# Eight row and output buffers in the expert tiles, numbers read six ahead, sums on GpSimd and two buffers of split rows in the tail, new orders of work

### Which function is being tuned?

```python
x = x + mixer(layernorm(x))     # state-space mixer: projection, convolution of 4 taps, SiLU, chunked scan,
                                # gate, RMS norm, output projection
# experts(layernorm(x)), 4096 rows of 256:
y = _swiglu(xf, sw1, sw2, sw3)                      # shared expert, 352 hidden
scores = jax.nn.softmax(xf @ gate_w, axis=-1)       # 8 experts
weights, indices = jax.lax.top_k(scores, 2)
cw = zeros(N, E).at[arange(N)[:, None], indices].add(weights)
for e in range(8):
    y = y + cw[:, e:e + 1] * _swiglu(xf, rw1[e], rw2[e], rw3[e])   # 176 hidden each
x = x + y
```

### What does the change do?

The row buffers `xs` and the output buffers `yo` of the tiles go from four to eight, and GpSimd reads destination and weight of a tile six tiles ahead of its scatter where it read them two ahead. In the tail, the split rows `xt_h`, `xt_l` get a second pair of buffers, in the freed expert weights; for the five sets of the tail GpSimd adds the picked outputs to `x1` ahead of VectorE's last addition (`finish`); for the three early sets VectorE adds them (`complete`); stores of the tail go out in halves; the first product of the tail is put among the last tiles. Buffers of products alternate by `turn` over the sets. The scatter of set 5's second choice moves from the mixer into the gap. All lists of the order of work are new.

```diff
         ORDER = {
-            "PE": "B3 Y2 M0 B4 G0 O0 A3 T1 K0 B5 Y3 S0 A0+ O1 E0 S1 T2 X0+ O2 R1 A1+ S2 T3 Y0+ S3 A2+ Z0+ "
-                   "O3 Z1+ Z2+ Z3+ T0+ B0+ B1+ Y1+ B2+",
...
+            "PE": "A2 Z1 Z2 Z3 T0 B0 Y1 B1 O0 B2 Y2 M0 T1 A3 B3 O1 G0 B4 B5 K0 T2 Y3 S0 A0+ O2 E0 R1 S1 X0+ "
+                   "S2 Y0+ S3 A1+ T3 Z0+ O3",
...
+                    if kind == "U" and j and m == NS - 3:
+                        continue
...
+        DEEP = 8
...
-        xs = stage[:, 0:4 * W].rearrange("p (b d) -> p b d", b=4)
-        yo = stage[:, 4 * W:4 * (W + DM)].rearrange("p (b d) -> p b d", b=4)
+        xs = stage[:, 0:DEEP * W].rearrange("p (b d) -> p b d", b=DEEP)
+        yo = stage[:, DEEP * W:DEEP * (W + DM)].rearrange("p (b d) -> p b d", b=DEEP)
...
+        LATER_LOADS = {16 + 8 * k: EARLY + k for k in range(3) if EARLY + k < NS - 1}
+        Y_ORDER = [3, 4, 0, 5, 1, 6, 2, 7]
...
-            "PE": "H00 H01 H02 M D00 K D01 H10 H11 R H12 D02 H20 D10 N D11 H21 D12 H22 D20 D21 D22",
...
+            "PE": "H00 H01 H02 D00 M K H10 H11 D01 R H12 D02 H20 N D10 H21 D11 H22 D12 D20 D21 D22",
+            "ACT": "X0 W0 S00 S01 W1 G00 S02 X1 Q M G01 G02 R W2 S10 S11 G10 X2 S12 W3 S20 G11 S21 G12 G20 "
+                   "S22 G21 W4 G22 X3",
...
-            "POOL": "P C U60 U61 U70 U71",
+            "POOL": "U51 U60 P C U61 U70 U71",
...
+            "PE": "H31 H32 D30 H40 H41 H42 D31 D32 H50 H51 D40 D41 D42 H52 H60 H61 D50 D51 H62 D52 H70 D60 "
+                   "H71 D61 D62 H72 D70 D71 D72",
...
+            "POOL": "C3 C4 C5 C6 C7",
...
+        def turn(i, j):
+            return (i * SB + j + EARLY + 1) % 2
+        def xts(i):
+            if i < EARLY or (i - EARLY) % 2 == 0:
+                return xt_h, xt_l
+            return [flat3(w)[:, 4 * CH * DM:4 * CH * DM + KD * TOK].rearrange("p (k n) -> p k n", k=KD)
+                    for w in (wr_h, wr_l)]
...
             def load_tile(t):
-                if t >= 4:
-                    need(sp, t_x_ps, t - 4, 1)
-                    need(sp, dest_ready, t - 4, 2)
+                if t >= DEEP:
+                    need(sp, t_x_ps, t - DEEP, 1)
+                    need(sp, dest_ready, t - DEEP, 2)
...
+            for i in range(EARLY, NS):
+                for b in range(2):
+                    need(sp, part_ready, i, b + 1)
+                    half = slice(2 * b, 2 * b + 2)
+                    sp.dma_start(out_v[SHARED[i], :, half], x1[SHARED[i]][:, half]).then_inc(stored.handle, 16)
...
                 if t >= 2:
                     tile_d(t - 2)
+                if t == TILES - 1:
+                    hidden(EARLY, 0)
...
-                need(act, h3_ps, i - 1, SB)
+                need(act, h3_ps, i - 1 if i <= EARLY else i - 2, SB)
...
             def finish(i):
...
+                if i >= EARLY:
+                    need(dve, combined, i - EARLY, 2)
...
+            def combine(i):
+                m = SHARED[i]
...
+                pool.wait_ge(rows_in[i].handle, y_loaded(i))
+                for k in range(2):
+                    if k:
+                        need(pool, combined, i - EARLY, 1)
+                    sig(G.tensor_tensor(flat(x1[m]), flat(x1[m]), flat(yb[i][:, k]), ALU.add), combined)
...
-            for t in range(2):
+            for t in range(6):
                 read_rows(t)
             for t in range(TILES):
-                if t + 2 < TILES:
-                    read_rows(t + 2)
+                if t + 6 < TILES:
+                    read_rows(t + 6)
                 scatter_tile(t)
+
+            play(TAIL["POOL"], {"C": combine})
```

More of the change, by code:

```diff
@@ L568, in mixer @@
         ORDER = {
[8 rows of a table removed]
+            "PE": "A2 Z1 Z2 Z3 T0 B0 Y1 B1 O0 B2 Y2 M0 T1 A3 B3 O1 G0 B4 B5 K0 T2 Y3 S0 A0+ O2 E0 R1 S1 X0+ "
+                   "S2 Y0+ S3 A1+ T3 Z0+ O3",
+            "ACT": "Z1 Z2 Z3 D0 B0 T0 B1 B2 Q0 O0 M0 T1 A3 B3 G0 O1 B4 N0 B5 T2 R0 C0 S0 A0+ E0 O2 S1 S2 X0+ "
+                   "S3 T3 A1+ Z0+ O3 A2+",
+            "DVE": "X0 Y0 A1 T0 A2 P0 D0 N0 B0 Y1 B1 Q0 T1 B2 Y2 A3 B3 G0 T2 B4 K0 B5 R0 Y3 R1 A0+ T3 R2 L0+",
+            "POOL": "I0 P0 T0 W1 Y2 I1 D0 W2 T1 I2 A3 O0 I3 V0 I4 Y3 O1 I5 B0+ T2 W3 Y0+ A0+ O2 U0 T3 W0+ A1+ "
+                   "O3 L0+ Y1+ U1 A2+",
         }
@@ L1317, in experts @@
         padded = sem("padded")
-        xs_in = [sem(f"xs_in{k}") for k in range(4)]
-        yo_stored = [sem(f"yo_stored{k}") for k in range(4)]
+        rows_in = [sem(f"rows_in{k}") for k in range(DEEP)]
+        yo_stored = [sem(f"yo_stored{k}") for k in range(DEEP)]
         t_x_ps = sem("t_x_ps")
@@ L1331, in experts @@
         t_yo = sem("t_yo")
-        y_in = [sem(f"y_in{k}") for k in range(NS)]
         combined = sem("combined", 2)
+        completed = sem("completed", 2)
         stored = sem("stored", 16)
         EARLY = 3
+        LATER_LOADS = {16 + 8 * k: EARLY + k for k in range(3) if EARLY + k < NS - 1}
+        Y_ORDER = [3, 4, 0, 5, 1, 6, 2, 7]
         SHARED = [6, 0, 1, 2, 3, 4, 5, 7]
@@ L1370, in raw, with y_loaded, flat3 @@
                 .rearrange("p (k n) -> p k n", k=KD)
+        def y_loaded(i):
+            return 16 * ((TILES - 1 - i) // DEEP + 1) + 32
+        def turn(i, j):
[5 more added lines that the diff above has]
+                    for w in (wr_h, wr_l)]
+        def flat3(w):
+            return w[:, :, :, :].rearrange("p m b n -> p (m b n)")
         def loads_until(m):
@@ L1419, in load_x1, with load_raw @@
             def load_x1(m):
+                m = SHARED[m]
                 sp.dma_start(x1[m], x1_d[m]).then_inc(x1_in[m].handle, 16)
-            def load_raw(m):
-                i = SHARED.index(m)
+            def load_raw(i):
+                m = SHARED[i]
                 if i >= 3:
@@ L1429, in load_tile @@
             def load_tile(t):
-                if t >= 4:
-                    need(sp, t_x_ps, t - 4, 1)
-                    need(sp, dest_ready, t - 4, 2)
+                if t >= DEEP:
+                    need(sp, t_x_ps, t - DEEP, 1)
+                    need(sp, dest_ready, t - DEEP, 2)
                 row = sp.value_load(tab[t:t + 1, 0:1], min_val=0, max_val=ROWS - P)
-                sp.dma_start(xs[:, t % 4, :], xs_d[bass.ds(row, P), :]).then_inc(xs_in[t % 4].handle, 16)
+                sp.dma_start(xs[:, t % DEEP, :], xs_d[bass.ds(row, P), :]).then_inc(rows_in[t % DEEP].handle, 16)
             def load_y(i):
                 for k in range(2):
[L1438 to L1442, removed]
+                    sp.dma_start(yb[i][:, k], y_of[SHARED[i], :, k]).then_inc(rows_in[i].handle, 16)
             load_weights(1)
@@ L1449, in _ @@
             conv_done(sp, 0)
-            load_raw(0)
             load_raw(1)
-            load_x1(0)
+            load_raw(2)
             load_x1(1)
+            load_x1(2)
             load_weights(3)
             load_weights(4)
-            load_raw(2)
-            load_x1(2)
+            for i in range(3, EARLY + 1):
+                load_raw(i)
+                if i < EARLY:
+                    load_x1(i)
             sp.wait_ge(consts.handle, 1)
@@ L1468, in _, with up @@
             conv_done(sp, 4)
-            for t in range(4):
+            for t in range(TILES):
                 load_tile(t)
[L1471 to L1479, removed]
-                load_y(i)
[L1481 to L1485, removed]
+                if t in LATER_LOADS:
+                    load_x1(LATER_LOADS[t])
+                    if LATER_LOADS[t] > EARLY:
+                        load_raw(LATER_LOADS[t])
+            for k in range(DEEP):
+                sp.wait_ge(yo_stored[k].handle, 16 * ((TILES - 1 - k) // DEEP + 1))
+            for i in Y_ORDER:
+                load_y(i)
+            for i in range(EARLY + 3, NS - 1):
+                load_x1(i)
+                load_raw(i)
+            for i in range(EARLY):
+                need(sp, completed, i, 2)
+                sp.dma_start(out_v[SHARED[i]], x1[SHARED[i]]).then_inc(stored.handle, 16)
+            for i in range(EARLY, NS):
[3 more added lines that the diff above has]
+                    sp.dma_start(out_v[SHARED[i], :, half], x1[SHARED[i]][:, half]).then_inc(stored.handle, 16)
+            sp.wait_ge(stored.handle, 16 * (EARLY + 2 * (NS - EARLY)))
         @block.tensor
         def _(pe):
-            def up(out, wh, wl, j):
+            def up(out, wh, wl, i, j):
+                th, tl = xts(i)
                 for k in range(KD):
                     cols = slice(k * P, (k + 1) * P)
-                    last = product(nc, out, wh[:, j, cols], wl[:, j, cols], xt_h[:, k, :], xt_l[:, k, :],
+                    last = product(nc, out, wh[:, j, cols], wl[:, j, cols], th[:, k, :], tl[:, k, :],
                                    k == 0, k == KD - 1)
@@ L1507, in hidden @@
                     pe.wait_ge(wl_ready.handle, 3)
[L1508 to L1511, removed]
+                need(pe, silu_ready, i, j - 1)
                 if i == EARLY and j < 2:
```

(72 more changed lines are left out.)

### Where does the old version spend its time?

One profiled execution on the slowest core, in us unless ns is written; L12 is line 12 of the kernel. 1 busy time (PEld: TensorE's weight loads), 2 busy tenths in 40 slices (PEclk: granted clock), 3 DMA queues, 4 the chain that ended last, 5 costly groups with the idle time before them and its releaser, 6 DMA issues. The chain is left out here.

```text
span 821.8 us, 14072 instructions
## 1 busy us (share of the span) xinstructions
PE 710.2 (86%) x4102; PEld 600.8 (73%) x4102; DVE 564.1 (69%) x1157; ACT 401.7 (49%) x892; POOL 424.9 (52%) x790
## 2 busy tenths in 40 slices
PE   3658899999899999999997863988999999988796
PEld 2537688787787877878776642878888889877585
DVE  5345987878879789797887444775656666655466
ACT  4564567765667665667653214733333333323221
POOL 3311755838477876787765665342545555540000
PEclk9888999999899998999988785998999999999999
DMA  5000001130120211200200006732434433339203
GB/s 194 26 1 1 0 27 52 52 110 1 59 98 8 96 53 52 100 30 28 77 27 27 27 33 257 186 105 85 131 112 144 127 116 103 110 93 416 87 27 103
DMA packets 39656, 69.41 MB, mean 84 GB/s; under 512 B 5405, under 2 KB 29342, under 8 KB 39328
## 3 DMA queue, kind: packets, MB, share of 16 engines
q1 hardware_dynamic: 33104, 51.60, 19.1%
q0 software_dynamic: 6480, 16.92, 5.7%
HBM read 39.91 MB, written 29.51 MB: 84 GB/s over the span
## 5 line engine op out<-in xcount | busy, mean ns | idle before, releaser
L1840 POOL DMA_INDIRECT picked_outputs<-stage,dest x71 | 70.0, 985 | 84.9 <-DVE stage L1798 80.2
L994 DVE SCALAR_TENSOR_TENSOR acc<-bank,vecs,acc 128x509 f32<-128x509 f32 x144 | 106.7, 746 | 9.9 <-ACT acc L888 6.2
L802 PEld LDWEIGHTS bank<-xdt,mix 128*128 128x128 f32 x512 | 65.0, 199 | 17.3 <-issue 17.0
L368 POOL DMA_INDIRECT sorted_tokens<-xn,slot x64 | 65.5, 1024 | 19.3 <-issue 14.6
L1675 ACT ACTIVATE sv<-ebank 128x176 f32<-128x176 f32 x71 | 22.5, 317 | 96.4 <-PE ebank L1565 96.4
L97 PE MATMUL ebank<-xt_h,ws_l 128*128 128x512 f32 x96 | 42.0, 437 | 30.3 <-DVE ws_l L1710 18.2
L817 PE MATMUL bank<-wo_n,yt 128*128 128x256 f32 x256 | 62.9, 390 | 2.1 <-ACT yt L902 2.1
L802 PE MATMUL bank<-xdt,mix 128*128 128x128 f32 (+1 forms) x512 | 62.9, 278 | 0.0
L1177 POOL TENSOR_TENSOR y<-y,xd 128x512 f32<-128x512 f32 x32 | 43.9, 1372 | 33.4 <-DVE y L1036 33.4
L817 PEld LDWEIGHTS bank<-wo_n,yt 128*128 128x128 f32 x256 | 47.0, 193 | 8.4 <-ACT yt L902 2.8
L1785 DVE TENSOR_TENSOR sv<-ebank,sv 128x176 f32<-128x176 f32 x71 | 24.2, 341 | 40.9 <-ACT sv L1675 39.8
(11 more groups left out here) (266 smaller groups left out, 2281.2 us busy)
## 6 DMA issues: line engine op xcount, KB each, us to landing
stage<-sorted_tokens SPq DMA_DIRECT2D x71, 130.0 KB, 2.1
u_ln<-u_in SPq DMA_DIRECT2D x8, 512.0 KB, 4.2
u_res<-u_in SPq DMA_DIRECT2D x8, 512.0 KB, 4.5
wr_h<-picked_outputs SPq DMA_DIRECT2D x8, 512.0 KB, 10.9
x_between_phases<-x_kept SPq DMA_DIRECT2D x6, 512.0 KB, 3.0
normalised_between<-xt SPq DMA_DIRECT2D x6, 512.0 KB, 5.2
ws_raw<-normalised_between SPq DMA_DIRECT2D x6, 512.0 KB, 4.9
x_in<-x_between_phases SPq DMA_DIRECT2D x6, 512.0 KB, 4.9
```

Source lines behind the costliest of these rows:

```text
L368: G.indirect_dma_start(self.xs_d, bass.IndirectOffsetOnAxis(self.slot[:, j, at:at + 1], 0), self.xn[:, b, c, :], None).then_inc(self.scatt ...
L802: last = nc.tensor.matmul(bank[5][:, cols], mix[:, j % 2, h, :], xdt[:, j % 2, cols], start=True, stop=True)
L994: sig(V.scalar_tensor_tensor(acc[:, g, late:], bank[g][:, 0:TOK - late], vecs[:, tap:tap + 1], acc[:, g, late:], ALU.mult, ALU.add), conv_ ...
L1840: G.indirect_dma_start(y_d, bass.IndirectOffsetOnAxis(dest[:, t:t + 1], 0), yo[:, t % 4, :], None, bounds_check=2 * PICK - 1, oob_is_err=F ...
```

### What were the times without the change?

| what | us |
|---|---|
| median of three runs | 823.84 |
| the profiled execution: its own time, span | 823.86, 821.8 |
| TensorE busy in the span | 710.2 (86%) |
| TensorE busy in 103 to 410 us (mixer, three windows) | 98.35 of 102, 97.61 of 103, 98.75 of 102 |
| TensorE busy in 452 to 493 us (end of the mixer) | 30.24 of 41 |
| first load of a tile, last result of a tile | 555.4, 732.8 |
| first product of the tail, end of the span | 734.2, 821.8 |

### What was predicted before the run?

TensorE was taken to bound the tiles while waiting for rows, and to be 97 per cent busy in the mixer. 823.8 - 17 - 18 - 5 - 3 = 781 us, set at 784 as terms rarely come in full; range 766 to 803.

### Did it help?

The edit saved 6.3% of the run time.

The changed kernel takes 774.21 us (median of four runs, 766.93 to 776.67) beside 824.58 us before (four runs): a ratio of 0.9373, with a 95% interval of 0.9298 to 0.9448, some 50 us off. The profiled execution of after is the shortest of its four, 766.93 us with a span of 765.2 us, so the traces differ by 56.6 us, 6 us more than the medians.

What follows compares the result with a forecast made beforehand.

Steps and rivals of the forecast that it cites:

- Mixer: First stage: all orders rotated and shuffled, TensorE busy 97 per cent there; 3 us off, either way uncertain.
- Tiles: Middle stage of 71 tiles: eight buffers and reading six ahead remove most waits for row transfers; 17 of 24 us off.
- Tail: Last stage: second split-row pair, sums off VectorE, last store in halves, one product filling the turn; 18 us off.
- the strongest way to the other side: Mixer orders cost TensorE 48 us and GpSimd's sums hold back finishes: about 832 us; chance of slower 0.05.
- Between the stages: Border from mixer to tiles: four GpSimd scatters move past it, but the last set's routing begins later; 5 us off.

### Why was the prediction right, and where it was mis-sized?

The prediction said 784 us, from 766 to 803; it is 774.2, on the forecast side and within the range. The nearness is in part luck: the mixer gave some 20 us more than its term, the tail and the stretch between the stages 8 us less than theirs. The main cause of the measured outcome is not the one that the forecast gave most weight to: with the four new orders of the mixer alone the kernel took 803.7 us beside 827.9 (3.1% less), about half of the whole 50 us.

- *Mixer, forecast 3 us.* This is the step that failed. It read "TensorE is busy 97 per cent" as little to gain. TensorE's last product of the mixer came 25.5 us earlier, and 19.9 us earlier with the four lists alone. Three things were overlooked. First, a busy share counts a product at the lower clock as busy for twice as long: a wait of 2.46 us was followed by 6 us at a granted clock of 0.50, in which products came every 0.43 us where 0.23 is usual. Five steps took 265.4 us before and 253.7 after, 4.4% less, though from 103 to 410 us TensorE's busy time rose only from 294.7 to 300.7 us of 307, by 2%, and the granted clock from 0.97 to 0.98. So fewer waits and a higher clock are both in it; in single windows the clock goes either way (0.93 before and 0.99 after from 205 to 256 us, 1.00 and 0.97 from 256 to 308), and how much each brings is not shown. The Trainium skill warns of the busy share too, in Perfetto Trace Analysis, section Identifying the Most-Contended Engine: the share of time that matmuls are busy is a poor measure of how near TensorE is to its limit. Its reason is another, that pipelined instructions look smaller in the trace; the traces here agree with the warning, as a stage that was 96% busy (294.7 of 307 us) gave up 4.4% of its step time. Second, the 97 per cent were those of the middle; the start (7.9 us won in the traces) and the last two steps with the drain (5.9 us) were not looked at, though TensorE was busy 30.24 of 41 us there. Third, the sum took each wait by itself. That does not work here in either direction: moving one piece so that TensorE no longer waits for the choice of experts made the kernel about 1% slower when it was moved on VectorE, and changed nothing when it was moved on TensorE, as the wait went to other products. Only the lists together lowered the sum of TensorE's waits between 60 and 440 us, from 24.7 to 16.5 us. Which of their moves carry this stays open.
- *Tiles, forecast 17 us.* Right in size and in the cause of the waits. From the first load to the last result it took 16.6 us less, and eight buffers with the numbers read six ahead, alone, gave 2.2% (808.9 us beside 827.9). The 2.155 us of a tile without a wait, times 71, was the right floor. The forecast said that a buffer is handed back late because GpSimd reads a tile's numbers behind its scatters, and before the change 64 of SyncE's 66 waits for a buffer do end with that reading (78.9 us). But it took both remedies as needed: with eight buffers and the numbers still read only two ahead, the kernel took 808.9 us too. SyncE still waits for the reading (60 times, 53.4 us), yet TensorE waits only 3.1 us for rows, as each buffer has so many tiles before it is wanted again.
- *Tail, forecast 18 us.* Mis-sized: 13.0 us in the traces. TensorE's waits for the split rows fell, from 4.3 to 1.4 us, and VectorE's sums at the end went, as forecast; these parts were not tried one by one. But the sums on GpSimd slowed VectorE: two splits of rows took 5.69 us where they need 1.28, two sums 6.68 where they need 2.48, and TensorE waited 5.5 us behind them. With the sums put back on VectorE alone, the tail took 71.3 us where it took 76.0, and the kernel 766.8 us. The forecast took this effect only as the strongest way to the other side, held back finishes, and not as a loss in the likely case; by the traces it is 4.7 of the 5 us that the term lacked.
- *Between the stages, forecast 5 us.* Right in its two parts and too large in its sum: the border shrank by 6.1 us, as four scatters moved past it, and the gap grew by 4.5 us, as the last set's routing begins later. 1.6 us are left. This rests on the traces: before, GpSimd's last four scatters keep it busy to 495.2 us and ScalarE goes on 4.3 us later; after, its last work of the mixer ends at 463.9 us and ScalarE goes on 4.0 us later. The last set's routing on GpSimd begins 1.8 us behind the border before and 12.5 us behind it after. With the mixer's new lists alone the wait at the border stayed 10.84 us, so they are not the cause; the moved scatters were not tried by themselves.

The terms add to 43 us forecast, cut to 40, and to 56.6 in the traces; the medians differ by 50. The kernels with one part alone leave less for the tail and the border: the mixer's new lists (a ratio of 0.9688) and the eight buffers (0.978) multiply to 0.9475, and from there to the 0.9373 of the whole change it is about 1.1%, some 9 us, where the traces show 14.6; the intervals are too wide to tell the two apart. With the mixer's term right, the total gain would have been put too high by what the tail and the border lacked.

### What carries over to other kernels?

Read a stage's slack from its own length against the time of its work at the full clock, not from the busy share of an engine whose clock falls in a wait: about half of what was won lay in a stage that was called 97 per cent busy. When a wait in a cycle of four engines is taken away by moving one piece, look for it at the next product; the sum of all waits tells more than one row of it, though it too shows only a part (it fell by 8 us where the kernel gained 24). Before work is moved from VectorE to GpSimd, ask which of VectorE's operations in that stretch read two tiles of SBUF.

### What did the runs show of the hardware that was not expected?

While GpSimd added two tiles of 128 x 1024 numbers (2.44 us each nearly alone, 2.93 us each in company), VectorE's operations with two inputs in SBUF took 2.85 us where they take 0.65 (a split of 128 x 512), 1.74 where they take 0.69 (a low half of 128 x 512) and 3.34 where they take 1.24 (a sum of 128 x 1024): up to about one operation of GpSimd more, each time. An operation with one input in PSUM kept its 0.68 us while GpSimd added (at 718.22 and 721.04 us). Transfers that landed at 400 GB/s slowed none of these operations once the sums were off GpSimd (1.28 us for two splits, 2.48 for two sums). The Trainium skill, SBUF — State Buffer, section Who interferes with whom, has the rule: a VectorE instruction with two inputs in SBUF contends with a GpSimd instruction that reads SBUF, the shared ports being an exclusive lock, while DMA does not contend with engines. The traces agree on the first and the last. On the lock they agree nearly: from 701.89 to 714.70 us the two engines did four additions of 2.44 us, two splits of 0.65 and two sums of 1.24, 13.5 us of work one after another, in 12.8 us (an estimate; GpSimd's spans are rough).
